# Four graph-layer products that take their transposed input out of PSUM, three of them with the copy to SBUF behind the split

**Trace summary.** How to read it: one execution, slowest core, us unless ns; L and a number is a source line. 1 busy time by engine, 2 the same in 40 slices (tenths; PEclk the granted TensorE clock), 3 DMA queues, 4 the chain that set the end, 5 groups by cost and what they waited for, 6 DMA issues and landing times. The chain is left out here.

```text
span 1150.0 us, 12961 instructions
## 1 busy us (share of the span) xinstructions
PE 969.2 (84%) x4365; PEld 748.7 (65%) x4365; DVE 757.2 (66%) x1473; ACT 628.7 (55%) x820; POOL 434.8 (38%) x360
## 2 busy tenths in 40 slices
PE   2978878799779788897987898779999999999963
PEld 2745366555467577686865776567877887877742
DVE  6575964565466578458855555557787788787756
ACT  2473376111135246544732443589889888888651
POOL 5775777777200000000000000775665676662020
PEclk8988988799899898999898898889999999999986
DMA  6168145966500240100032205798877877883001
GB/s 218 41 251 321 45 168 208 335 194 191 153 4 1 81 176 1 38 1 1 1 115 63 79 1 195 138 173 219 164 141 142 162 152 135 157 158 56 1 27 37
DMA packets 60848, 136.29 MB, mean 119 GB/s; under 512 B 17280, under 2 KB 17280, under 8 KB 58112
## 3 DMA queue, kind: packets, MB, share of 16 engines
q0 software_dynamic: 28320, 52.54, 24.7%
q1 hardware_dynamic: 29840, 77.89, 19.1%
q10 hardware_dynamic: 2640, 5.24, 1.3%
HBM read 105.60 MB, written 30.05 MB: 118 GB/s over the span
## 5 line engine op out<-in xcount | busy, mean ns | idle before, releaser
L1672 POOL DMA_INDIRECT wB<-xa_dram,src_i x64 | 110.1, 1721 | 510.5 <-DMA xa_dram<-xab 425.0
L193 PE MATMUL ps<-parts 128*128 128x512 f32 x792 | 192.8, 404 | 29.3 <-DVE parts L180 27.9
L193 PEld LDWEIGHTS ps<-parts 128*128 128x128 f32 x792 | 153.6, 196 | 68.7 <-issue 19.6
L1834 PE MATMUL ps<-oh,m_hl 128*128 128x512 f32 x512 | 124.7, 396 | 1.1 <-DVE m_hl L1747 1.1
L1681 POOL DMA_INDIRECT wB<-xb_dram,dst_i x64 | 105.7, 1652 | 23.4 <-issue 19.2
L1834 PEld LDWEIGHTS ps<-oh,m_hl 128*128 128x128 f32 x512 | 93.9, 188 | 20.5 <-DVE m_hl L1747 2.0
L143 PE MATMUL ps<-W2h,hh 128*128 128x512 f32 x256 | 101.5, 397 | 3.3 <-DVE hl L1736 3.3
L143 PE MATMUL ps<-W2l,hh 128*128 128x512 f32 x256 | 101.1, 395 | 0.0
L143 PE MATMUL ps<-W2h,hl 128*128 128x512 f32 x256 | 100.9, 394 | 0.0
L861 PE MATMUL ps<-xT,local_f 128*128 128x512 f32 x140 | 79.3, 658 | 5.7 <-DVE xT L697 5.3
L612 POOL DMA_INDIRECT s<-s_dram,pair_i x70 | 70.6, 1008 | 30.8 <-issue 21.0
(11 more groups left out here) (352 smaller groups left out, 2067.3 us busy)
## 6 DMA issues: line engine op xcount, KB each, us to landing
ec_dram<-ec SPq DMA_DIRECT2D x16, 1024.0 KB, 4.3
wB<-ec_dram SPq DMA_DIRECT2D x32, 512.0 KB, 6.3
s_dram<-wB SPq DMA_DIRECT2D x4, 2048.0 KB, 7.4
wB<-in_L_gnn_W_dram SPq DMA_DIRECT2D x4, 2048.0 KB, 12.2
wA<-in_L_gnn_W_dram SPq DMA_DIRECT2D x2, 2048.0 KB, 10.2
wB<-in_L_gnn_W_dram SPq DMA_DIRECT2D x1, 4096.0 KB, 15.2
wA<-in_L_gnn_W_dram SPq DMA_DIRECT2D x3, 1024.0 KB, 11.8
wA<-in_L_gnn_Wfc_dram SPq DMA_DIRECT2D x1, 2048.0 KB, 19.9
```

The lines of the kernel that those rows point to most:

```text
L193: m = pe.matmul(self.ps[:, bank + n, :], a[:, i % 2, 0, cols], b[:, i % 2, 1, :], start=first and j == 0, stop=last and j == 2)
L1672: pool.indirect_dma_start(g[:, k % G, u, :], None, st["xa_dram"], Offset(ap=cx.src_i[:, B * k + u:B * k + u + 1], axis=0), compute_op=ALU. ...
L1834: m = pe.matmul(ps[:, 4 + c, :], a[:, 1 - r, u, c * P:(c + 1) * P], oh[:, 1 - r, u, :], start=False, stop=False)
```

**Old kernel.**

| what | before |
|---|---|
| median of 3 runs | 1152.72 us (1151.48 to 1152.76) |
| the profiled execution, its time | 1152.03 us |
| the profiled execution, its span | 1150.0 us |
| mean granted TensorE clock | 0.923 |
| TensorE matmul busy | 969.2 us (84%) |
| VectorE busy | 757.2 us (66%) |
| ScalarE busy | 628.7 us (55%) |
| L193, the matmuls of the split products | 792 in tiles of three phases: 192.8 us |

**Task.**

```python
# layer 0: sparse attention, then
x = x + att @ Wo + bo
x = x + silu(ln(x) @ W1 + b1) @ W2 + b2
# layer 1: two graph attention layers of 4 heads x 256, and a product
h = (x @ W).reshape(n, H, C)
e = leaky_relu((h * a_src).sum(-1)[src] + (h * a_dst).sum(-1)[dst])
out = segment_sum(h[src] * softmax_by_dst(e), dst)      # twice, then @ Wfc + bfc
# layer 2: W1 is (512 + 64) x 1024
h = relu(concat([x, mean_of_edge_attr], -1) @ W1 + b1)
out = x + h @ W2 + b2
# layer 3: messages over 8192 edges
h = mish(concat([x[src], x[dst], edge_attr]) @ W1 + b1)
agg = segment_sum(mish(h @ W2 + b2), dst)
out = norm(x + mish(concat([x, agg]) @ W3 + b3) @ W4 + b4)
```

**Patch.** In `attention_out` the copy to SBUF goes away and the split reads PSUM. In the other three phases the first half of the product (its first four steps) reads PSUM, and the copies, which the second half needs, stand behind the split of these four steps on both engines. In `gat` the first half now writes banks 4 to 7 and the second half banks 0 to 3 (`bank(b)` is `b ^ 4` there), and later uses of the banks follow.

```diff
 # attention_out
-                  chunks([(attT[:, k, :], cx.wA[:, 3, k, :]) for k in range(CT)], 4)
+                  chunks([(ps[:, k, :], cx.wA[:, 3, k, :]) for k in range(CT)], 4)
...
-        for c in range(1, CT, 2):
-            dve.wait_ge(sem["tr"], c + 1)
-            dve.tensor_copy(attT[:, c, :], ps[:, c, :]).then_inc(sem["attT"], 1)
         split.vector(dve, 0, CT)
...
-        for c in range(0, CT, 2):
-            act.wait_ge(sem["tr"], c + 1)
-            act.activation(attT[:, c, :], ps[:, c, :], ACT.Copy).then_inc(sem["attT"], 1)
-        act.wait_ge(sem["attT"], CT)
+        act.wait_ge(sem["tr"], CT)
         act.wait_ge(st["s_wo"], 16)
         split.scalar(act, 0, CT)
 # gat
+    turned = x_in is not None
+    def bank(b):
+        return b ^ 4 if turned else b
-        chunks([(xT[:, k, :], W[:, k, half * C:(half + 1) * C]) for k in range(kt)], 4 * half)])
+        chunks([(ps[:, k, :] if turned and half == 0 else xT[:, k, :], W[:, k, half * C:(half + 1) * C])
+                for k in range(kt)], bank(4 * half))])
...
-        if x_in is not None:
+        if turned:
+            split.vector(dve, 0, kt)
             for c in range(1, kt, 2):
-                dve.wait_ge(st["s_xT1"], c + 1)
                 dve.tensor_copy(xT[:, c, :], ps[:, c, :]).then_inc(sem["xT"], 1)
-        split.vector(dve, 0, kt + 2)
+        split.vector(dve, kt if turned else 0, kt + 2)
...
-        if x_in is not None:
+        if turned:
+            act.wait_ge(st["s_xT1"], kt)
+            split.scalar(act, 0, kt)
             for c in range(0, kt, 2):
-                act.wait_ge(st["s_xT1"], c + 1)
+                act.wait_ge(split.s_low, 2 * (c + 1))
                 act.activation(xT[:, c, :], ps[:, c, :], ACT.Copy).then_inc(sem["xT"], 1)
             act.wait_ge(sem["xT"], kt)
-        split.scalar(act, 0, kt + 2)
+        split.scalar(act, kt if turned else 0, kt + 2)
...
         filler(pe, cx, 7, 5)
-        if x_in is not None:
+        split.tensor(pe, 0, kt, s_mm=sem["mm"])
+        if turned:
             pe.wait_ge(sem["xT"], kt)
-        split.tensor(pe, 0, 2 * kt, s_mm=sem["mm"])
+        split.tensor(pe, kt, 2 * kt, s_mm=sem["mm"])
 # residual_layer (vector; scalar; tensor)
+        split.vector(dve, 0, CT)
         for c in range(1, CT, 2):
-            dve.wait_ge(st["s_xT2"], c + 1)
             dve.tensor_copy(cx.xT[:, c, :], ps[:, c, :]).then_inc(sem["xT"], 1)
-        split.vector(dve, 0, 4)
...
+        act.wait_ge(st["s_xT2"], CT)
+        act.wait_ge(st["s_w5"], 32)
+        split.scalar(act, 0, CT)
         for c in range(0, CT, 2):
-            act.wait_ge(st["s_xT2"], c + 1)
+            act.wait_ge(split.s_low, 2 * (c + 1))
             act.activation(cx.xT[:, c, :], ps[:, c, :], ACT.Copy).then_inc(sem["xT"], 1)
         act.wait_ge(sem["xT"], CT)
         act.wait_ge(sem["w"], 32)
-        act.wait_ge(st["s_w5"], 32)
-        split.scalar(act, 0, CT + 3)
+        split.scalar(act, CT, CT + 3)
...
         filler(pe, cx, 7, 5)
+        split.tensor(pe, 0, CT + 1, s_mm=sem["h"])
         pe.wait_ge(sem["xT"], CT)
-        split.tensor(pe, 0, n1, s_mm=sem["h"])
+        split.tensor(pe, CT + 1, n1, s_mm=sem["h"])
 # edge_mlp (scalar; vector and tensor likewise)
+        act.wait_ge(st["s_xT3"], CT)
+        act.wait_ge(st["s_w6"], 16)
+        split.scalar(act, 0, CT)
         for c in range(0, CT, 2):
-            act.wait_ge(st["s_xT3"], c + 1)
+            act.wait_ge(split.s_low, 2 * (c + 1))
             act.activation(cx.xT[:, c, :], ps[:, c, :], ACT.Copy).then_inc(sem["xT"], 1)
         act.wait_ge(sem["xT"], CT)
-        act.wait_ge(st["s_w6"], 16)
-        split.scalar(act, 0, 2 * CT)
+        split.scalar(act, CT, 2 * CT)
```

More of the change, by code:

```diff
@@ L882, in attention_out @@
     att = cx.sb("att", [P, NT, C], F32, tmp)
-    attT = cx.xT
     x1 = cx.sb("x1", [P, NT, C], F32, tmp)
@@ L1221, in gat @@
     rd = cx.sb(tag + "rd", [P, NT * H1], F32, tmp)
+    ps = cx.ps
+    turned = x_in is not None
+    def bank(b):
+        return b ^ 4 if turned else b
     split = Split(cx, tag + "x", parts[:], [
         step for half in range(2) for step in
-        chunks([(xT[:, k, :], W[:, k, half * C:(half + 1) * C]) for k in range(kt)], 4 * half)])
+        chunks([(ps[:, k, :] if turned and half == 0 else xT[:, k, :], W[:, k, half * C:(half + 1) * C])
+                for k in range(kt)], bank(4 * half))])
     names = ("small", "count", "ones", "tr", "xT", "mm", "h", "al", "als2", "asb", "asc", "mx", "z", "emax", "dd", "db",
@@ L1311, in outputs @@
             dve.wait_ge(sem["agg"], i + 1)
-            dve.reciprocal(rd[:, i:i + 1], ps[:, n, C1:C1 + 1]).then_inc(sem["rd"], 1)
+            dve.reciprocal(rd[:, i:i + 1], ps[:, bank(n), C1:C1 + 1]).then_inc(sem["rd"], 1)
         logits(0)
@@ L1355, in _ @@
             act.activation(h[:, n, 2 * half:2 * half + 2, 0:C1],
-                           ps[:, i, :].rearrange("p (q c) -> p q c", q=2), ACT.Copy).then_inc(sem["h"], 1)
+                           ps[:, bank(i), :].rearrange("p (q c) -> p q c", q=2), ACT.Copy).then_inc(sem["h"], 1)
         def al_src(q):
             act.wait_ge(sem["asb"], q + 1)
-            act.activation(al_b[:, q, :], ps[:, q, :], ACT.Copy).then_inc(sem["asc"], 1)
+            act.activation(al_b[:, q, :], ps[:, bank(q), :], ACT.Copy).then_inc(sem["asc"], 1)
         al_src(0)
@@ L1370, in outputs @@
                 act.wait_ge(sem["rd"], i + 1)
-                act.activation(o[:, n, q * C1:(q + 1) * C1], ps[:, n, 0:C1], ACT.Copy, scale=rd[:, i:i + 1]
+                act.activation(o[:, n, q * C1:(q + 1) * C1], ps[:, bank(n), 0:C1], ACT.Copy, scale=rd[:, i:i + 1]
                                ).then_inc(sem["o"], 1)
@@ L1382, in _ @@
                 i = q * NT + s
-                bank = 4 + 2 * (q % 2)
+                logit = bank(4 + 2 * (q % 2))
                 act.wait_ge(sem["db"], 2 * (q + 1))
@@ L1386, in _ @@
                     act.wait_ge(sem["pm"], i - 1)
-                act.activation(ex[:, i % 2, 0, :], ps[:, bank, :], ACT.Exp, bias=al[:, s, 0, q:q + 1]
+                act.activation(ex[:, i % 2, 0, :], ps[:, logit, :], ACT.Exp, bias=al[:, s, 0, q:q + 1]
                                ).then_inc(sem["ex1"], 1)
                 act.wait_ge(sem["ex1"], i + 1)
-                act.activation(ex[:, i % 2, 1, :], ps[:, bank + 1, :], ACT.Exp, bias=als2[:, s, q:q + 1]
+                act.activation(ex[:, i % 2, 1, :], ps[:, logit + 1, :], ACT.Exp, bias=als2[:, s, q:q + 1]
                                ).then_inc(sem["ex2"], 1)
@@ L1401, in _, with spread @@
         filler(pe, cx, 7, 5)
-        if x_in is not None:
+        split.tensor(pe, 0, kt, s_mm=sem["mm"])
+        if turned:
             pe.wait_ge(sem["xT"], kt)
-        split.tensor(pe, 0, 2 * kt, s_mm=sem["mm"])
-        def spread(bank, column, done):
+        split.tensor(pe, kt, 2 * kt, s_mm=sem["mm"])
+        def spread(b, column, done):
             for n in range(NT):
-                m = pe.matmul(ps[:, bank, n * P:(n + 1) * P], column(n).to_broadcast([P, P]), cx.ident[:],
+                m = pe.matmul(ps[:, b, n * P:(n + 1) * P], column(n).to_broadcast([P, P]), cx.ident[:],
                               start=True, stop=True)
@@ L1414, in _ @@
         for q in range(2):
-            spread(q, lambda n: al[:, n, 0, q:q + 1], sem["asb"])
+            spread(bank(q), lambda n: al[:, n, 0, q:q + 1], sem["asb"])
         def spread_dst(q):
@@ L1421, in spread_dst @@
             for k in range(2):
-                spread(4 + 2 * (q % 2) + k, lambda n: dd[:, k, n, q:q + 1], sem["db"])
+                spread(bank(4 + 2 * (q % 2)) + k, lambda n: dd[:, k, n, q:q + 1], sem["db"])
         pe.wait_ge(sem["ones"], 1)
@@ L1436, in _ @@
                     pe.wait_ge(sem["o"], NT * (q - 1) + n + 1)
-                product(pe, ps[:, n, 0:C1 + 2],
+                product(pe, ps[:, bank(n), 0:C1 + 2],
                         [(pr[:, q % 2, s, n * P:(n + 1) * P], h[:, s, q, 0:C1 + 2]) for s in range(NT)]
@@ L1518, in residual_layer @@
                   [step for half in range(2) for step in
-                   chunks([(W1[:, k, half * C:(half + 1) * C], cx.xT[:, k, :]) for k in range(CT)]
+                   chunks([(W1[:, k, half * C:(half + 1) * C], (ps if half == 0 else cx.xT)[:, k, :]) for k in range(CT)]
                           + [(W1e[:, half * C:(half + 1) * C], cx.ea_mean[:])], 4 * (1 - half))]
@@ L1622, in edge_mlp @@
                   [step for k in range(2) for step in
-                   chunks([(cx.xT[:, c, :], W[:, k * CT + c, :]) for c in range(CT)], 4 * (1 - k))]
+                   chunks([((cx.xT if k else ps)[:, c, :], W[:, k * CT + c, :]) for c in range(CT)], 4 * (1 - k))]
                   + chunks([(W3x[:, c, :], cx.xT[:, c, :]) for c in range(CT)], 4))
@@ L1686, in _ @@
     def _(dve):
+        split.vector(dve, 0, CT)
         for c in range(1, CT, 2):
-            dve.wait_ge(st["s_xT3"], c + 1)
```

(5 more changed lines are left out.)

**After the run.** Faster: a run takes 0.87% less time than it did.

| what | before | after |
|---|---|---|
| median of 7 runs each | 1152.72 us (1144.28 to 1155.34) | 1141.62 us (1137.51 to 1143.17) |
| ratio, 95% interval | 1 | 0.9913 (0.989 to 0.9936) |
| the profiled execution, its time | 1152.03 us | 1137.51 us |
| the profiled execution, its span | 1150.0 us | 1135.4 us |
| mean granted TensorE clock | 0.923 | 0.934 |

The kernel became 11.1 us faster. The profiled execution of after is the fastest of its seven, so its span differs from that of before by more, 14.6 us. Where the span went is read phase by phase; a phase begins with the first DMA that SyncE issues in it.

A forecast was written before the change was run, and what follows sets the result against it. Phase starts bound by waits for parts and copies, then TensorE at about 2.7 us a step. Terms 1.2 + 3.8 + 4.3 + 3.0 = 12.3 us, taken as 11.5: 1141.2 us, between 1137.5 and 1146.5.

The forecast's parts named there:

- The start of a phase is on the path: Four phase starts: nothing overlaps the product's first step; removing copies gives 1.4 us each in gat and edge_mlp, 1.2 in attention_out.
- slack of both engines: Behind step four: the moved copies (1.3 us) fit, as parts are ready about 1.3 us before TensorE wants them.
- residual_layer: Its product starts 4.6 us earlier, clock adds 1.0 us, step five waits about 1.25 us more; net 4.3 us.
- The short gap keeps the clock: Starts of gat and edge_mlp: less TensorE idle time ahead of the product keeps the clock, 2.4 and 1.6 us more.
- slow case: Copies on TensorE's path in three phases, clock drops there, clock gains stay out: about 1155 us; chance of slower 0.01.

**Why the prediction came out right, and which of its steps did not.**

The main cause of the measured gain of 11.1 us (ratio 0.9913, 0.989 to 0.9936; 8.0 us when the same kernel was measured again, ratio 0.993, 0.9903 to 0.9956) is that the products of four phases start 0.9 to 4.8 us sooner, with residual_layer as the largest part: it became 4.7 us shorter, 3.6 of them by one wait. The forecast of 1141.2 us met 1141.62, but one of its terms was too large, and that the total came so close is in part luck.

In what follows a step is the work on 128 rows of the contraction, 12 matmuls; the first step of a product is timed from TensorE's start on it to ScalarE's next split, which waits for that step.

**The start of a phase is on the path: shown at the start, not for every whole phase.** The prediction took 1.4 us off gat and edge_mlp and 1.2 us off attention_out. The product began 1.44 us earlier after the phase's start in gat (3.50 to 2.06), 1.14 in edge_mlp (3.46 to 2.32), 0.94 in attention_out (8.10 to 7.16). In edge_mlp the five filler matmuls met the low clock this time, and their 2.5 us set the start. The prediction also had the moved copies fit into the slack of both engines; in gat and edge_mlp TensorE idled 0.31 us ahead of step five, where it had been 0.15. And a lead at the start need not last. In two profiles of gat with equally short first steps, 3.02 us in a kernel whose gat was that of before and 3.07 us with the change, step five began 1.2 us earlier with the change, and yet the phase took 85.94 and 85.92 us: some 30 us in, 16 small matmuls of the attention scores took 3.75 us with the change, at a clock of 0.50, and 2.69 us without.

**residual_layer: right in mechanism and size.** The prediction took 4.6 us for a start that no longer waits for 64 late rows of W1, 1.0 for the clock, and 1.25 back at the fifth step; net 4.3. Measured were 4.8 (7.13 to 2.32), 1.2 (first step 4.70 to 3.49) and 1.2 us back. The phase became 4.7 us shorter (68.83 to 64.14 us). It took 68.5 to 68.8 us in three profiles of kernels that had it as before, and 63.5 to 64.2 us in three that had it changed. With that one wait moved and the copies left in front, it took 65.24 us: the wait alone is 3.6 us. With the copies moved and the wait left ahead of the first step, it took 70.19 us, 1.4 us more than before, because VectorE makes the copies ahead of its residual sums, and TensorE waits 1.42 us for it at step five instead of 0.22. So the copies pay only once the wait is gone. Together the two save 4.7 us, not the 3.6 - 1.4 = 2.2 us of their separate effects: behind the wait the copies had been hidden, and without it they would be on the path. These are lengths of the phase, one profile for each of the two single edits; in the whole times the wait alone came to 2.0 us, at most 3.5 by the interval.

**The short gap keeps the clock: this is the step that failed.** The gap is TensorE's idle time right ahead of the product, behind the filler, its matmuls on zeros. The prediction booked 2.4 us in gat and 1.6 us in edge_mlp, since a gap of 2.06 us had gone with a clock of 0.50 and a gap of 0.59 us with 1.00. That the clock sets the length of the first step is right: with the filler taken out of the changed kernel, the gap was 2.97 us, the clock 0.50 and the first step 5.52 us, though its operands came out of PSUM. That a gap of either size decides the clock is not. In a kernel whose gat phase was that of before, the gap was 2.07 us, the clock stayed at 1.00 and the first step took 3.02 us, where the first trace had 5.50. With the change in gat, and gaps of 0.6 us or none in the records, it took 3.07, 3.81, 3.90 and 4.66 us in four profiles. In the second gat layer, which the change never touched, the gap was 0.46 to 0.61 us and the clock fell in all eight profiles; TensorE had also idled 3.00 us ahead of the filler there. The means are 4.3 us (two profiles without the change) against 3.9 us (four with it) in gat, and 4.6 against 3.8 us in edge_mlp: 0.4 and 0.8 us in place of 2.4 and 1.6. So few profiles bound this only roughly.

What the comparison left out is the time before the gap. The 0.59 us came from the last phase, and in the 12 us ahead of it TensorE never idled for more than 1.00 us (first row below, of the kernel before). Ahead of gat it idles 4.77 us during the layer norm (second row, of the changed kernel), and in all eight profiles the clock was at 0.50 for a stretch before that phase began.

```profile
1094.66 1.40 PE L151 MATMUL ps<-zero_r 128*128 128x512 f32 x5 [1.00 <-PEq L69]
```

```profile
391.15 3.47 PE L135 MATMUL ps<-ident,x 128*128 128x128 f32 x16 [4.77 <-DVE x L119]
```

In five of the eight starts of gat and edge_mlp with the change and its filler, the clock was still at 0.50 when the phase began, so the gap had nothing left to keep. Windows of one of them, gat in the kernel that had the wait of residual_layer put back (the phase begins at 396.17):

```profile
394.17:396.17 2.00, 1.09 (x6) 0.69 (x4) 0.00 (x0) 0.00 (x0) 0.00 (x0) 0.50 0.00 0
396.17:398.17 2.00, 1.95 (x5) 1.49 (x5) 1.40 (x4) 1.91 (x4) 0.00 (x0) 0.50 0.47 106
```

In the other three the clock was at 1.00; it held in two and fell in one. In the last phase it held in seven of eight profiles; in the eighth it fell to 0.56 and the first step took 4.64 us, after the same idle times. So the idle time ahead of a phase does not decide alone either, and no run changed it.

The Trainium skill ("TensorE: Matmul & The Clock Gate", section "What's actually happening") says that the window of activity behind the clock gate is free-running and does not start with the kernel, and calls the number of slow matmuls at a kernel's start "run-variable". The traces agree that it varies: 3.07 and 4.66 us for the same instructions after the same gap. They do not show why.

**The sum.** Starts and residual_layer give 1.4 + 1.1 + 0.9 + 4.7 = 8.2 us, and the clock's 0.4 + 0.8 = 1.2 us more: 9.4 us, between the two measurements of 11.1 and 8.0 us. The mean lengths of whole phases (gat and edge_mlp with five filler matmuls) come to the same total with other parts: attention_out 0.2 us longer, gat 1.0, residual_layer 4.8 and edge_mlp 3.8 us shorter. The prediction's terms added up to 12.3 us, and 11.5 were taken, so the first measurement of 11.1 us flatters it. With residual_layer as before and the other three phases changed, the kernel was 4.7 us faster (ratio 0.996, 0.9934 to 0.9985); starts alone give 3.5 us there, and with the prediction's 4.0 us for the clock it would be 7.5, which that interval does not exclude. The prediction's slow case of about 1155 us comes to 1155.7 to 1156.9 us from its own terms; nothing rests on it.

**What the phases of one pair of traces hide.** attention_out came out 0.3 us longer after the change although it reached its layer norm 1.0 us sooner, since later the clock fell to 0.50 for about 3 us behind an idle TensorE. Windows of attention_out, after, and then of the second profile of the same kernel, where the clock held and the phase took 87.64 us instead of 89.31:

```profile
330.23:333.23 3.00, 0.00 (x0) 0.00 (x0) 0.66 (x3) 2.24 (x4) 0.00 (x0) 0.94 0.00 0
333.23:336.23 3.00, 2.79 (x13) 2.82 (x14) 1.43 (x4) 0.00 (x0) 0.00 (x0) 0.50 0.00 0
```

```profile
329.08:332.08 3.00, 0.07 (x1) 0.10 (x2) 0.93 (x3) 1.97 (x3) 0.00 (x0) 1.00 0.00 0
332.08:335.08 3.00, 3.00 (x21) 2.45 (x21) 2.47 (x5) 1.35 (x2) 0.00 (x0) 1.00 0.00 0
```

Over eight profiles the phase took 87.6 to 91.0 us with the change and 89.0 to 90.2 without, so that no gain of the whole phase is shown. No run isolated it.

**What stays open.** edge_mlp took 393.8 to 395.4 us in the four profiles with the change and its filler, and 397.8 and 398.9 us in two without: about 3.8 us, of which 2.0 are there at the end of the first step. Some 1.8 us more come in the next 80 us, where the edge loop fills its pipeline and the clock falls in some stretches. Whether this follows from the earlier start or from luck was not tried. Nor was the mean effect of the clock at a phase start, which would take many profiles. The second gat layer, whose code the change leaves alone, took 109.0 us in two profiles of kernels with the first layer as before and 106.4 to 107.1 us in the five with it changed, as its clock came back about 3 us later in the two. But it took 106.67 us too in the kernel before with more filler, so this may be chance.

**What to carry to other kernels.**

Look at the head of each phase for what the first step waits for and does not need. A wait for late data that only a later step reads was worth 3.6 us of its phase; taking the copies out of a start brought 0.9 to 1.4 us. Work that is moved off a phase's start needs slack behind, and what else the same engine has there decides whether it fits: here 1.2 of 2.5 us came back at step five. Where TensorE idles for some microseconds, don't book the clock of one trace as a gain; take a second profile of the same code first, and compare what the engine did before the phase, not only the gap inside it.

**What the runs showed of the hardware that was not expected.**

- The clock at a phase start differs between executions of the same instructions: first steps of 3.07 to 4.66 us in gat with the change, 3.02 and 5.50 without.
- Filler matmuls are no free insurance. At the high clock five of them took 1.4 us and at the low clock 2.5; twelve took 5.3 us in gat at the low clock and held the product back by 1.6 us.
- Reading an operand out of PSUM costs the split nothing. ScalarE's rounding copy took 0.60 us out of PSUM and 0.63 out of SBUF, and VectorE's subtraction 0.69 us in both cases. The Trainium skill ("VectorE: DVE Perf Modes", section "The TRN2 errata — SBUF-src ops pay a fixed extra latency per instruction") has a fixed cost of 172 cycles for ScalarE from PSUM and 224 from SBUF, an estimated 0.04 us apart at its 1.2 GHz, and the 0.03 us measured come near that. It has 120 against 58 cycles for VectorE, so that PSUM would be slower; for this subtraction, with one of its two operands in PSUM, the trace does not show that.
